# One wide transposing DMA per tile in place of eight: the gated output hn of a linear-attention layer

**Profiler page.** The page is one execution under the profiler, slowest core; times in us unless marked ns, Lnnn a source line. Parts: engine busy times, 40 slices in busy tenths (PEclk is TensorE's granted clock), DMA queues, the critical chain, the costliest instruction groups (busy, mean ns, idle before and its releaser), DMA issues.

```text
span 2910.3 us, 79607 instructions; the slowest of 8 cores (2894.8 to 2910.3 us)
## 1 busy us (share of the span) xinstructions
PE 2590.0 (89%) x30793; PEld 1532.4 (53%) x30918; DVE 1753.4 (60%) x3058; ACT 1397.6 (48%) x1893; POOL 759.7 (26%) x726
## 2 busy tenths in 40 slices
PE   5888888888888888886549999999999999999998
PEld 4566666665666566564324444444444444444444
DVE  2576777777777778777735455455455455455453
ACT  3667666666666667565214333333333333333332
POOL 2445564554555465454200000000000000000000
PEclk9899999999999999998669999999999999999999
DMA  9343334334433334433520000000000000000000
GB/s 188 97 118 114 107 126 135 122 114 126 126 112 125 129 112 134 132 102 114 193 101 15 23 22 30 23 23 30 23 22 30 23 23 30 23 22 30 23 23 22
DMA packets 108732, 224.43 MB, mean 77 GB/s; under 512 B 48976, under 2 KB 61392, under 8 KB 107728
## 3 DMA queue, kind: packets, MB, share of 16 engines
q1 hardware_dynamic: 104480, 203.53, 20.8%
q0 software_dynamic: 3888, 15.80, 3.2%
HBM read 180.54 MB, written 46.14 MB: 78 GB/s over the span
## 4 chain that ended last, share of the span: by engine, by line
PE 73%; DVE 7%; issue 7%; SPq 6%; DMA 3%; POOL 2%; ACT 1%; DVEq 0%; POOLq 0%; ACTq 0%
PE Fp L1056 15%; PE Fp L1076 15%; PE Fp L1063 15%; SPq L477 6%; PE Gp L721 5%; PE Gp L864 4%; PE Fp L899 4%; PE Gp L751 3%; PE Gp L738 2%; PE Gp L793 2%; PE Gp L1044 2%; PE Fp L907 2%; DMA hnfm<-hn 2%; DVE x1t L1263 1%; POOL rsm L645 1%
## 5 line engine op out<-in xcount | busy, mean ns | idle before, releaser
L1056 PE MATMUL Fp<-wg,xqfm 128*128 128x512 fp8e4 x2048 | 485.5, 380 | 1.3 <-ACT xqfm L1635 1.3
L1063 PE MATMUL Fp<-wu,xqfm 128*128 128x512 fp8e4 x2048 | 484.7, 380 | 0.0
L1076 PE MATMUL Fp<-wd,hqfm 128*128 128x512 fp8e4 x2048 | 447.2, 379 | 0.0
L1650 ACT ACTIVATE sil<-Fp,xsc 128x512 f32<-128x512 f32 x256 | 176.1, 688 | 562.1 <-PE Fp L1056 562.0
L1380 DVE SCALAR_TENSOR_TENSOR h<-Fp,xsc,sil 128x512 f32<-128x512 f32 x256 | 192.0, 750 | 371.5 <-PE Fp L1063 368.7
L702 POOL TENSOR_TENSOR lnv<-lnv,mhalf 128x1 f32<-128x1 f32 x32 | 17.6, 549 | 1404.0 <-DVE lnv L1420 1404.0
L1063 PEld LDWEIGHTS Fp<-wu,xqfm 128*128 128x128 bf16 x2048 | 200.7, 98 | 242.6 <-issue 1.6
L1076 PEld LDWEIGHTS Fp<-wd,hqfm 128*128 128x128 bf16 x2048 | 200.3, 98 | 241.4
L1056 PEld LDWEIGHTS Fp<-wg,xqfm 128*128 128x128 bf16 x2048 | 194.1, 98 | 207.3 <-issue 3.2
L721 PE MATMUL Gp<-xfm,wqkvT 128*128 128x256 bf16 x2048 | 248.8, 275 | 39.0 <-ACT qkvs L1493 24.3
L721 PEld LDWEIGHTS Gp<-xfm,wqkvT 128*128 128x128 bf16 x2048 | 192.2, 98 | 68.5 <-issue 42.2
(11 more groups left out here) (182 smaller groups left out, 4350.5 us busy)
## 6 DMA issues: line engine op xcount, KB each, us to landing
wblk<-w SPq DMA_DIRECT2D x192, 512.0 KB, 5.5
x1t<-x SPq DMA_DIRECT2D x32, 512.0 KB, 4.7
x1s<-x1t SPq DMA_DIRECT2D x32, 512.0 KB, 2.9
x1g<-x1s SPq DMA_DIRECT2D x32, 512.0 KB, 3.2
out<-ot SPq DMA_DIRECT2D x32, 512.0 KB, 2.6
w8s<-w8o SPq DMA_DIRECT2D x96, 128.0 KB, 4.3
xfm<-xT POOLq DMA_DIRECT2D x15, 512.0 KB, 6.7
hnfm<-hn SPq DMA_TRANSPOSE x256
```

What stands on the lines that cost most here:

```text
L1056: r = e.matmul(psg, lhsT=xqfm[:, xb + ic * 128: xb + (ic + 1) * 128], rhs=wg8[:, ic * INNER + cc * 512: ic * INNER + (cc + 1) * 512], star ...
L1063: r = e.matmul(psu, lhsT=xqfm[:, xb + ic * 128: xb + (ic + 1) * 128], rhs=wu8[:, ic * INNER + cc * 512: ic * INNER + (cc + 1) * 512], star ...
L1076: r = e.matmul(psolA if oc == 0 else psolB, lhsT=hqfm[:, kk * 128:(kk + 1) * 128], rhs=wd8[:, kk * 1024 + oc * 512: kk * 1024 + (oc + 1) * ...
L1650: e.activation(out=sil[:, (cc % 2) * 512:(cc % 2) * 512 + 512], in_=psg, func=AF.Silu, scale=xsc[:, 4 + 2 * (t % 2):5 + 2 * (t % 2)]).then ...
```

**Timings so far.**

| what | value |
|---|---|
| time, median of 3 runs | 2921.01 us (2914.54 to 3063.32) |
| the profiled execution's own time | 2911.88 us |
| its span on the slowest core (core 4) | 2910.3 us |
| spans of the 8 cores | 2894.8 to 2910.3 us |
| mean granted TensorE clock, core 4 | 0.962 |
| busy: PE, DVE, ACT, POOL | 89%, 60%, 48%, 26% |
| chain that ended last: share of L477 on the SyncE queue | 6% |
| chain that ended last: share of the DMA hnfm<-hn | 2% |

**Computes.**

```python
mixed = silu(causal_conv(hidden @ W_qkv.T)); z = hidden @ W_z.T
q, k, v = split(mixed)                      # 8 key heads, 16 value heads of 64
# per token and head:
S = S * exp(g); delta = (v - S^T k) * beta; S = S + k (x) delta; o = S^T q
h = o * silu(z)
h = h * rsqrt(mean(h*h, over the 64 of a head) + EPS) * norm_weight   # this is hn
attn = h.reshape(s, 1024) @ W_out.T
x = layernorm(x + attn)
x = layernorm(x + down(silu(gate(aq(x))) * up(aq(x))))   # ternary weights, 8-bit activations
```

**Patch.** The eight transposing DMAs of a tile, each of 128x128, become one of 128x1024, whose destination is the same buffer seen as eight blocks. Its semaphore rises by 16 per tile where it rose by 128, and the two waits on it follow.

```diff
--- before.py
+++ after.py
@@ -473,9 +473,7 @@
             e.wait_ge(s_hn, p + 1)
             if p >= 1:
                 wait_filled(e, ("OUT", p - 1, 1))
-            for ic in range(8):
-                e.dma_start(out=hnfm[:, ic * 128:(ic + 1) * 128], in_=hn[:, ic * 128:(ic + 1) * 128],
-                            transpose=True).then_inc(s_hnf, 16)
+            e.dma_start(out=hnfm[:].rearrange("p (i c) -> p i c", i=8), in_=hn[:], transpose=True).then_inc(s_hnf, 16)
         sync_w(e, t, 2)
         if has_tile(t):
             if t >= 2:
@@ -857,7 +855,7 @@
         if u not in unit_at:
             return
         wait_bank_free(e, u)
-        e.wait_ge(s_hnf, 128 * (tau + 1))
+        e.wait_ge(s_hnf, 16 * (tau + 1))
         if tau == 0:
             e.wait_ge(s_wov, 2)
         for m in range(8):
@@ -1249,7 +1247,7 @@
         if not has_tile(p):
             return
         e.wait_ge(s_rs, p + 1)
-        e.wait_ge(s_hnf, 128 * p)
+        e.wait_ge(s_hnf, 16 * p)
         e.tensor_tensor(out=heads(hn[:], 16), in0=heads(OW[:], 16),
                         in1=rsm[:].unsqueeze(2).broadcast_to([128, 16, 64]), op=ALU.mult).then_inc(s_hn, 1)
```

**Effect.** The edit saved 1.3% of the run time.

The kernel after took 2882.31 us (median; 2876.38 to 3043.79, 4 runs), the kernel before beside it 2918.2 us (2914.54 to 3063.32, 4 runs). The ratio is 0.9874, with a 95% interval of 0.9845 to 0.9904: faster by 1.3%, about 36 us. The highest value of each kernel is a slow run (in that of the kernel after, the cores of one die ran at a granted clock of 0.90 where the others had 0.96 to 0.97); such runs are left out of the ratios, and no profile here is of one.

A forecast was written before the change was run, and what follows sets the result against it. In the first 1475 us, TensorE's in-order list was taken to wait on SyncE's serial transposes. Shorter waits (40 us) plus faster matmuls (9 us) made 49 us, 30 us kept: 2921 - 30 = 2891 us, range 2830 to 2935 us.

The forecast's parts named there:

- the outcome given the highest chance: Whole kernel: a time within 2% of the kernel before, chance 0.66; faster by over 2% had 0.24, slower 0.10.
- The main cause: Before the output projection, TensorE waits for eight serial transposing DMAs on SyncE: 67.7 us in 18 of 32 tiles.
- The cost of the wide issue: SyncE queue: 0.35 us fixed plus 8 x 0.88 us, so 7.4 us instead of 9.6, 2.2 us saved per tile.
- The size of the waits: TensorE before the projection: mean wait 3.8 us in 18 tiles, so 2.2 us fits into each, 40 us.
- The slow first matmuls: Projection's first seven recorded matmuls: 1.44 us slower in each of 18 tiles, 26 us; about a third, 9 us, returns.
- What is given back: Of 49 us gained, 30 us kept, since inversion rounds and the chain over VectorE will wait instead.
- The strongest way to be slower: Wide transpose moves its blocks only after the issue, landing 3 us later in 32 tiles: 3017 us; slower chance 0.10.
- The highest gain that the prediction named: If the issue were all fixed cost, the whole wait and slow matmuls go: 67.7 + 26 = 94 us, 2827 us.

**Why the prediction was right in its time, and where its steps missed.**

The forecast was 2891 us with a range of 2830 to 2935 us; measured were 2882.31 us. The place and the wait were right, and so was the outcome given the highest chance, a change within 2% (measured 1.3%). That the sum came out so near is in part luck: the saving by issue was put too low, and the waits that it could shorten and the slow matmuls too high.

- **The main cause, forecast and shown.** TensorE waited for hnfm, the transposed hn, since the eight issues went one after the other on the SyncE queue and the last had to land. On core 4 this wait fell from 67.7 to 19.8 us, over the eight cores from 62.2 to 19.3 us. That the earlier landing is the cause is shown by a pair of kernels with the one wide transpose and seven small spare ones per tile, whose result nothing reads: with the spares behind it the kernel took 2883.66 us, with the spares ahead of it 2931.79 us, beside 2918.37 us of the kernel before, run with them. With the spares behind, the SyncE queue was as busy as before the change and all of the gain stayed; so the loads and stores that go out sooner gave nothing.
- **The cost of the wide issue: missed, and this is the step that failed.** The prediction split the 1.23 us that an issue of 128x128 holds the queue into 0.35 us fixed and 0.88 us that grows with the width, from the plain DMAs' issue, and came to 7.4 us for the wide one and 2.2 us saved per tile. Measured on core 4: 1.28 us for 1024 columns, 1.25 us for 256, 1.23 us for 128. The cost is one per issue, and the start of the last issue moves forward by the whole 9.66 us. A plain DMA's issue, 0.33 to 0.38 us, was no measure for a transposing one. It also let the 5.38 us to the landing begin at the end of the eighth issue, where they begin with it; their sum, 15.04 us, is not touched by that.
- **The size of the waits: missed.** The prediction spread 67.7 us over 18 tiles, 3.8 us each. One of them, the last tile's, was 27.9 us; the other 17 had (67.7 - 27.9) / 17 = 2.3 us each. A shift of 9.66 us did away with them wholly, 39.8 us, and took 8.1 us off the last one. The rest of the last wait, 19.8 us, is 3.5 us from the issue to the first matmul and 16.3 us ahead of the issue, which no form of transpose shortens: the making of hn and the store of a weight block that stands before the transpose on the queue. The 40 us that the prediction put for this term stand beside 47.9 us measured on that core.
- **The slow first matmuls: missed.** Seven recorded matmuls of the projection had taken 3.11 us instead of 1.67 us in the tile that was read, and this was taken for each of the 18. In the trace of core 4 before, it was 2.88 to 3.19 us after five of those waits and 2.36 us after a sixth, and 1.67 us after eleven others, the last tile aside. Over all of them that was 7.9 us more, not 26 us. And such groups stayed after the change, in other places: seven of 2.50 to 3.19 us, five of them right behind the longer waits for Sb that are told below. The mean of a projection matmul went from 412 to 409 ns, and the granted clock from 200 to 1400 us stayed at 0.96. The term gave about nothing, where 9 us stood in the sum.
- **What is given back: right in kind, half right in place.** The prediction kept 30 of 49 us, since the inversion rounds and the chain over VectorE would wait instead; the rows that it names for this show only the transposes. Measured over the cores, 42.9 us of wait went and 31.7 us of span, so 74% was kept. The rest went not to the inversion rounds but to one wait for VectorE: TensorE waits for Sb, the running state that VectorE writes in bf16, 22.1 us before and 32.9 us after. The timelines of VectorE and of GpSimd, core 4 after, show how:

```profile
701.63 1.28 DVE L1210 TENSOR_TENSOR Ut<-Fp,OW 64x512 bf16<-64x512 f32 x2 [1.62 <-PE Fp L935]
702.84 2.10 DVE L1137 TENSOR_SCALAR wcap<-wblk 128x1024 bf16<-128x1024 f32 x1
704.87 0.67 DVE L1261 TENSOR_TENSOR x1t<-Gp,x1t 128x512 f32<-128x512 f32 x1
705.47 0.67 DVE L1218 TENSOR_TENSOR Sb<-Fp,Sf 128x512 bf16<-128x512 f32 x1
```

```profile
702.41 1.98 POOL L687 TENSOR_TENSOR btri<-beta,tri 128x1024 bf16<-128x1024 f32 x1 [0.33 <-POOL gv L661]
704.36 2.35 POOL L689 TENSOR_TENSOR gtri<-gv,tri 128x1024 f32<-128x1024 f32 x1
```

  The projection (Gp) is now done at 703.5 us, but VectorE, which takes the units of its list in order, sits in the rounding of a weight block (wcap), 2.10 us where its median is 0.69 us. Its next units, the sum into x1t and then Sb, come later for that, and TensorE, core 4, stands:

```profile
706.28 0.44 PE L935 MATMUL Fp<-Sb,Pn 64*64 64x64 bf16 x16 [1.84 <-DVE Sb L1218]
...
1119.10 0.64 PE L935 MATMUL Fp<-Sb,Pn 64*64 64x64 bf16 x16 [2.73 <-DVE Sb L1218]
```

  In most tiles this wait is 0.68 us. In six (of core 4) it is 1.79 to 2.73 us, and those six give 9.8 of the 10.9 us that were added. The long rounding came seven times after the change (2.05 to 2.61 us), six of them in these six tiles, and five times before it (2.35 to 2.61 us), where the wait for Sb behind it was never over 1.01 us: VectorE had slack there. On core 4, from 150 to 1480 us, it waited 60.4 us for the projection before the change (32 waits) and 18.3 us after it (28 waits). The slack hid the rounding as long as TensorE itself was late. This reading is from the traces; no run took the rounding away.
- **The strongest way to be slower.** It was that the wide transfer would land later than it saves, 3017 us. The landing did become longer: on core 5, where both traces give it, the median from issue to landing went from 2.8 us for 128 columns to 5.2 us for 1024. That is 2.4 us more beside 9.66 us of issues saved. With the seven spare ones ahead of it, the wide transfer landed 3.1 us after its issue began (median of the same core), so not all of the 5.2 us is due to its width.

The highest gain that the prediction named was 94 us, if an issue cost the same whatever its width. That is what was measured of the issue, and the gain is still far off: 19.8 us of it stayed as the wait of the last tile, the 26 us of slow matmuls gave about nothing, and 10.9 us came back as the wait for Sb. 94 - 19.8 - 26 - 10.9 = 37 us, beside a span of core 4 that fell by 40.5 us.

**What to carry to other kernels.**

Count the instructions that stand between a producer and its consumer on one queue, not their bytes: here seven transposing issues fewer per tile, of 1.23 us each, were worth 36 us of 2918 us only because they stood ahead of the transfer that TensorE waited for; the same seven behind it cost nothing. Before a wait's mean is multiplied by its count, look at its longest one: one of 18 waits held 41% of the total, at the end of a stage, where nothing overlaps. Once the data is there before the next engine comes for it, having it still sooner brings nothing: four transposes of 128x256 (2878.86 us) were as good as one of 128x1024. And look at what stands ahead of the transfer in its queue: the store of a weight block held the transpose back by 1.15 us in the last tile.

**What the runs showed of the hardware that was not expected.**

- The issue of a transposing DMA holds the SyncE queue for 1.19 to 1.34 us (medians of the eight cores in the five kernels run), whether it moves 16 rows of 128 columns, or 128 rows of 128, 256 or 1024 columns; a plain DMA of 512 KB takes 0.33 to 0.39 us there (medians of three lines, core 4 before).
- Each transposing DMA of hn adds 32 packets of under 512 bytes, whatever its width: 104480 packets on the queue with eight per tile, 100384 with four, 97312 with one, which is 4096 / (4 x 32 tiles) and 7168 / (7 x 32 tiles). A spare one of 16x128 adds 48, the packets of its 4 KB included: (108064 - 97312) / 224.
- A rounding of 128x1024 (wcap) on VectorE takes 0.67 to 0.70 us, except where it begins while GpSimd works on a 128x1024 product. Of the 1536 in the traces of the kernels before and after, all cores, 1245 overlap no such product and 206 begin up to 0.25 us ahead of one; none of these is longer than 0.70 us. The other 85 begin during one, take 0.92 to 2.61 us and end 0.53 to 0.56 us after it has ended. So the rounding is held up when it begins second; that GpSimd is the cause was not tried by a run. In the Trainium skill, "GPSIMD Engine Reference", section "1. Specifications", the SBUF interfaces of GpSimd are said to be shared with VectorE, with contention for VectorE's instructions in a 2-port performance mode or with two SBUF inputs. The rows agree with a shared interface; the rounding has one input, and in which mode it ran they do not show.
